# Attention of one batch moved beside the expert groups, and the first tiles scattered straight from SBUF

**Trace summary.** One profiled execution on the slowest core, in us unless ns is written; L12 is line 12 of the kernel. 1 busy time (PEld: TensorE's weight loads), 2 busy tenths in 40 slices (PEclk: granted clock), 3 DMA queues, 4 the chain that ended last, 5 costly groups with the idle time before them and its releaser, 6 DMA issues.

```text
span 1841.8 us, 27221 instructions
## 1 busy us (share of the span) xinstructions
PE 1158.8 (63%) x7656; PEld 938.6 (51%) x7656; DVE 896.5 (49%) x2467; ACT 545.0 (30%) x1081; POOL 1049.0 (57%) x1041
## 2 busy tenths in 40 slices
PE   1532244889998988644653585489899988880000
PEld 0322234777887877413342354377788777770000
DVE  2365353232335655576966755623233555553333
ACT  1322112343443433303131133144345433330000
POOL 2037777776017666177754777477700665536776
PEclk7665657999999999776875787699999998985555
DMA  9696997999999999543432443599998999984333
GB/s 392 261 346 236 382 345 246 351 398 347 308 322 356 360 335 333 198 140 106 143 115 86 140 154 126 192 328 356 361 319 313 344 348 350 324 292 131 113 112 104
DMA packets 175084, 484.08 MB, mean 263 GB/s; under 512 B 34464, under 2 KB 108640, under 8 KB 146144
## 3 DMA queue, kind: packets, MB, share of 16 engines
q1 hardware_dynamic: 110240, 222.24, 33.7%
q0 software_dynamic: 50880, 159.45, 25.0%
q10 hardware_dynamic: 13824, 100.67, 15.9%
HBM read 249.44 MB, written 232.78 MB: 262 GB/s over the span
## 4 chain that ended last, share of the span: by engine, by line
PE 31%; DMA 18%; POOL 16%; DVE 13%; issue 11%; SPq 8%; ACT 2%; POOLq 0%; DVEq 0%; ACTq 0%
PE bank L1005 11%; POOL gat L477 9%; DMA wdn<-in_w_dn_dram 9%; POOL z_sorted L460 7%; PE bank L1026 7%; SPq L339 6%; DMA e_out<-eo 5%; PE bank L990 4%; PE bank L1049 2%; DVE X L699 2%; DMA z_rows<-zr 2%; PE bank L1099 2%; PE bank L1068 1%; DMA gat<-e_out,idx 1%; DVE bn L719 1%
## 5 line engine op out<-in xcount | busy, mean ns | idle before, releaser
L477 POOL DMA_INDIRECT gat<-e_out,idx x512 | 528.7, 1033 | 470.1 <-issue 337.6
L460 POOL DMA_INDIRECT z_sorted<-gat,idx x512 | 510.0, 996 | 315.4 <-DVE idx L871 160.3
L1005 PE MATMUL bank<-wgu,zT 128*128 x3072 | 425.5, 296 | 14.7 <-DVE hid L677 9.4
L1005 PEld LDWEIGHTS bank<-wgu,zT 128*128 128x128 f32 x3072 | 388.1, 205 | 83.4 <-issue 83.4
L699 DVE SCALAR_TENSOR_TENSOR X<-gat,w,X 128x256 f32<-128x256 f32 x512 | 247.9, 484 | 156.3 <-DMA gat<-e_out,idx 142.0
L1026 PE MATMUL bank<-wdn,hT 64*128 64x256 f32 x1536 | 229.2, 418 | 90.2 <-DMA wdn<-in_w_dn_dram 50.3
L688 DVE COPY eo<-bank 128x512 f32<-128x512 f32 x192 | 132.7, 691 | 269.1 <-PE bank L1026 164.6
L520 ACT ACTIVATE zT<-bank 128x512 f32<-128x512 f32 x384 | 208.9, 596 | 75.5 <-PE bank L990 66.9
L990 PE MATMUL bank<-ident,rows 128*128 128x128 f32 x1536 | 203.5, 276 | 25.8 <-DMA rows<-z_sorted 24.7
L1026 PEld LDWEIGHTS bank<-wdn,hT 64*128 64x128 f32 x1536 | 141.1, 193 | 132.4 <-issue 115.7
L530 ACT ACTIVATE eo<-bank 128x512 f32<-128x512 f32 x192 | 114.7, 597 | 286.7 <-PE bank L1026 178.0
(11 more groups left out here) (142 smaller groups left out, 917.4 us busy)
## 6 DMA issues: line engine op xcount, KB each, us to landing
rows<-z_sorted ACTq DMA_DIRECT2D x96, 1024.0 KB
e_out<-eo SPq DMA_DIRECT2D x96, 1024.0 KB
wdn<-in_w_dn_dram SPq DMA_DIRECT2D x768, 64.0 KB
z_sorted<-eo POOLq DMA_DIRECT2D x12, 2048.0 KB, 37.0
z_sorted<-eo SPq DMA_DIRECT2D x12, 2048.0 KB, 24.3
z_rows<-zr SPq DMA_DIRECT2D x32, 256.0 KB, 3.2
gat<-z_rows SPq DMA_DIRECT2D x8, 1024.0 KB, 5.9
wgu<-in_w_gu_dram SPq DMA_DIRECT2D x8, 1024.0 KB, 16.3
```

The lines of the kernel that those rows point to most:

```text
L460: pool.indirect_dma_start(z_sorted[n % 2], bass.IndirectOffsetOnAxis(idx[:, n % 2, j, k:k + 1], 0), gat[:, j, :], None, bounds_check=last_ ...
L477: pool.indirect_dma_start(gat[:, slot * HALF_K + r, :], None, e_out[n % 2], bass.IndirectOffsetOnAxis(idx[:, n % 2, j, k:k + 1], 0), bound ...
L1005: mm = nc.tensor.matmul(bank[GU][:, j * P:(j + 1) * P], zT[:, j, kc, :], wgu[:, kc * P:][:, bass.ds(e[j], P)], start=(kc == 0), stop=(kc = ...
```

**Timings so far.**

| | before |
|---|---|
| time, median of 3 runs | 1831.74 us (1826.11 to 1842.98) |
| the profiled execution's own time | 1843.69 us |
| its span | 1841.8 us |
| TensorE busy | 1158.8 us (63%) |
| GpSimd busy | 1049.0 us (57%) |
| VectorE busy | 896.5 us (49%) |
| ScalarE busy | 545.0 us (30%) |
| DMA, whole span | 484.08 MB, 263 GB/s |

**Reference program.**

```python
x = x + 0.5 * ffn(layernorm(x))
x = x + attention(layernorm(x))
x = x + 0.5 * ffn(layernorm(x))

def attention(x):                       # x: 4 x 1024 x 256
    r = sigmoid(x @ Wr.T); k = x @ Wk.T; v = x @ Wv.T
    scale = exp(pos[:, None] * log(clip(sigmoid(decay), 1e-7))[None, :])
    out = r * cumsum(k * v / clip(scale, 1e-10), axis=1) * scale
    normed = (out - mean(out, (1, 2))) * rsqrt(var(out, (1, 2)) + 1e-5)
    return (normed * gn_weight + gn_bias) @ Wo.T

def ffn(h):                             # 64 experts, hidden 64, top 8 of each token
    shared = sigmoid(h @ gate) * ((silu(h @ Sg.T) * (h @ Su.T)) @ Sd.T)
    w, e = top_k(softmax(h @ router.T), 8); w = w / sum(w)
    return shared + sum_k w[k] * down[e[k]] @ (silu(G[e[k]] @ h) * (U[e[k]] @ h))
```

**Patch.** The steps of the attention of batch 0 come off the stage behind the groups and are put beside the last 21 groups of pass 1, one step or a few behind a group (`beside_steps`, `block_steps`); there they use two PSUM banks in turn, and buffers of the routing for their tiles and state. Pass 0 keeps its normalised tiles in `gat`, from where the scatter reads them, so it has no store to `z_rows` and no load from it; its two routings are interleaved (`first_routes`). Of the 32 adding steps of pass 1, 26 go beside batch 1 and the routing of pass 2, and 6 behind its slots; the first tiles of pass 2 for the scatter are loaded into `eo`. In the diff, cut to its core, `...` marks what is left out; it is mainly the same buffers' new shapes and names.

```diff
+EARLY = 26
+LEAD = 14
...
+def beside_steps(b):
+    yield 27, ("ln_a", b)
+    for c in range(2):
+        q = 28 + 7 * c
+        for i in range(2):
+            yield q + i - 4 * c, ("zn", b, c, i)
+            yield q + i + 1 - c, ("za", b, c, i)
+            yield q + i + 1 - c, ("za_out", b, c, i)
+        for m in range(KC):
+            yield q + 3 + 2 * m - c, ("kv", b, c, m)
+            yield q + 4 + 2 * m - c, ("r", b, c, m)
+    yield 41, ("gn_mean", b)
+    yield 42, ("gn_var", b)
+    for i in range(PAIRS):
+        yield 43 + i, ("wo", b, i)
+
...
 def attended_half(n):
     b = (n % 2) * HB
-    return (list(attend_steps(b)) + spread(list(attend_steps(b + 1)), list(route_steps(n, 0)))
+    return (([] if n == 2 else list(attend_steps(b))) + spread(list(attend_steps(b + 1)), list(route_steps(n, 0)))
             + list(route_steps(n, 1)))
 
 
-def block_steps(n, tiles):
+def first_routes():
+    first, second = list(route_steps(0, 0)), list(route_steps(0, 1))
+    ln, pairs, tail = first[:1], first[1:-2], first[-2:]
+    ln2, pairs2, tail2 = second[:1], second[1:-2], second[-2:]
+    return (ln + pairs[:3] + ln2 + pairs[3:PAIRS + 1] + pairs2[:1] + pairs[PAIRS + 1:PAIRS + 2] + tail[:1] + pairs2[1:2]
+            + pairs[PAIRS + 2:] + pairs2[2:3] + tail[1:] + pairs2[3:] + tail2)
...
+def block_steps(n, tiles, beside=()):
+    beside = sorted(beside, key=lambda x: x[0])
...
+        while beside and q - QUADS >= beside[0][0]:
+            yield beside.pop(0)[1]
     yield "end", n
     yield from tiles
 
 
 def schedule():
     for n in range(2):
-        yield from route_steps(n, 0)
-        yield from route_steps(n, 1)
+        if n:
+            yield from route_steps(n, 0)
+            yield from route_steps(n, 1)
+        else:
+            yield from first_routes()
         yield from slot_steps(n)
         yield from weight_steps(n)
     tiles = [[("tile", n, j, c) for j in range(HT_TILES) for c in range(2)] for n in range(PASSES)]
-    yield from block_steps(0, tiles[0])
+    yield from block_steps(0, tiles[0], beside_steps(0))
...
-    yield from spread(attended_half(2), tiles[1])
-    yield from slot_steps(2)
-    yield from spread(attended_half(3), list(weight_steps(2)))
+    second = ("zin", 2, 1)
+    yield from spread(attended_half(2) + [step for step in slot_steps(2) if step != second], tiles[1][:EARLY])
+    after = attended_half(3)
+    yield from spread(after[:LEAD], tiles[1][EARLY:])
+    yield second
+    yield from spread(after[LEAD:], list(weight_steps(2)))
...
+    def pick(b, bank):
+        if b:
+            return bank
+        turn[0] += 1
+        return (S0, S1)[turn[0] % 2]
+
     for step in schedule():
         kind = step[0]
         if kind == "za":
-            claim(step, (S0, S1, ZA, ZB)[2 * step[2] + step[3]])
+            claim(step, pick(step[1], (S0, S1, ZA, ZB)[2 * step[2] + step[3]]))
         elif kind == "kv":
-            claim(("k",) + step[1:], S0)
-            claim(("v",) + step[1:], S1)
+            claim(("k",) + step[1:], pick(step[1], S0))
+            claim(("v",) + step[1:], pick(step[1], S1))
...
+        def zTa(b, c):
+            return zT_rows[:, :, c * CH:(c + 1) * CH] if b else lm[:, :, :]
+
+        def state(b):
+            return st_rows if b else st_keys
+
+        def zra(b, i):
+            return eo[:, 1, 2 * i:2 * i + 2, :] if b else zr[:, i, :, :]
...
+        def scatter_from(n, j, z):
+            return eo[:, 0, j:z, :] if n == 2 and j < TILES else gat[:, j:z, :]
+
+        def routed(n, h, p):
+            if n:
+                return zr[:, p % 2, :, :]
+            return gat[:, h * TILES + 2 * p:h * TILES + 2 * p + 2, :]
...
-                    if s < PAIRS:
+                    if s < PAIRS and n:
...
-                    for p in range(2):
-                        sp.wait_ge(z_stored[p], GOLD * (n + 1) * HB * 2)
-                    if n % 2:
-                        for j in range(h * TILES, (h + 1) * TILES):
-                            sp.wait_ge(scattered[j], TOPK * GOLD * n)
-                    elif n:
-                        sp.wait_ge(combined, 2 * (n * HT_TILES - 1 + h))
-                    t = ((n % 2) * HB + h) * TILES
-                    sp.dma_start(gat[:, h * TILES:(h + 1) * TILES, :],
-                                 z_rows[t * P:(t + TILES) * P, :].rearrange("(t p) c -> p t c", p=P)).then_inc(z_back[h], GOLD)
+                    if n:
+                        for p in range(2):
+                            sp.wait_ge(z_stored[p], GOLD * n * HB * 2)
+                        if n % 2:
+                            for j in range(h * TILES, (h + 1) * TILES):
+                                sp.wait_ge(scattered[j], TOPK * GOLD * n)
+                        elif h == 0:
+                            sp.wait_ge(eo_out[0], GOLD * OCTS)
+                        if h or n % 2:
+                            sp.wait_ge(combined, 2 * (n // 2) * 2 * HT_TILES)
+                        t = ((n % 2) * HB + h) * TILES
+                        sp.dma_start(scatter_from(n, h * TILES, (h + 1) * TILES),
+                                     z_rows[t * P:(t + TILES) * P, :].rearrange("(t p) c -> p t c", p=P)).then_inc(z_back[h], GOLD)
...
-                        pool.wait_ge(z_back[j // TILES], GOLD * (n + 1))
+                        if n:
+                            pool.wait_ge(z_back[j // TILES], GOLD * n)
+                        else:
+                            pool.wait_ge(z_done[0], PAIRS * (j // TILES + 1))
                     for k in range(TOPK):
                         pool.indirect_dma_start(z_sorted[n % 2], bass.IndirectOffsetOnAxis(idx[:, n % 2, j, k:k + 1], 0),
-                                                gat[:, j, :], None, bounds_check=last_slot,
+                                                scatter_from(n, j, j + 1).rearrange("p a c -> p (a c)"), None, bounds_check=last_slot,
...
-                if kind == "za":
+                if kind == ("za" if step[1] else "zn"):
                     b, c, i = step[1:]
                     if (c, i) == (0, 0):
                         act.wait_ge(stats_done[1], b + 1)
                         if b == 0:
+                            for p in range(2):
+                                act.wait_ge(z_stored[p], GOLD * PAIRS)
+                        if b == 1:
                             act.wait_ge(eo_out[1], GOLD * OCTS)
```

More of the change, by code:

```diff
@@ L133, in bank_uses @@
 def bank_uses():
-    uses, taken, before = {}, [0] * 8, {}
+    uses, taken, before, turn = {}, [0] * 8, {}, [0]
     def claim(key, bank):
@@ L142, in bank_uses @@
         if kind == "za":
-            claim(step, (S0, S1, ZA, ZB)[2 * step[2] + step[3]])
+            claim(step, pick(step[1], (S0, S1, ZA, ZB)[2 * step[2] + step[3]]))
         elif kind == "kv":
-            claim(("k",) + step[1:], S0)
-            claim(("v",) + step[1:], S1)
+            claim(("k",) + step[1:], pick(step[1], S0))
+            claim(("v",) + step[1:], pick(step[1], S1))
         elif kind == "r":
-            claim(step, (ZA, ZB)[step[3]])
+            claim(step, pick(step[1], (ZA, ZB)[step[3]]))
         elif kind == "gn_mean":
-            claim(step, S1)
+            claim(step, pick(step[1], S1))
         elif kind == "gn_var":
-            claim(step, S0)
+            claim(step, pick(step[1], S0))
         elif kind == "wo":
-            claim(step, (S0, S1, ZA, ZB)[step[2]])
+            claim(step, pick(step[1], (S0, S1, ZA, ZB)[step[2]]))
         elif kind == "route":
@@ L195, in build @@
         bn6 = sb("bn6", [P, TILES, 6])
-        mv = sb("mv", [P, 2, TILES, 2])
+        mv = sb("mv", [P, 3, TILES, 2])
         ve = sb("ve", [P, TILES])
-        rstd = sb("rstd", [P, 2, TILES])
+        rstd = sb("rstd", [P, 3, TILES])
         newt_i = sb("newt_i", [P, TILES], I32)
         newt = sb("newt", [P, TILES])
-        shift = sb("shift", [P, 2, TILES])
-        th = sb("th", [P, TILES])
+        shift = sb("shift", [P, 3, TILES])
+        th = sb("th", [P, 2, TILES])
         th1 = sb("th1", [P, TILES])
@@ L206, in build @@
         s_hT = sb("s_hT", [I, 2 * P])
-        logit = sb("logit", [P, TILES, E])
+        lm = sb("lm", [P, KC, CH])
+        logit = lm[:, 0, :].rearrange("p (t e) -> p t e", t=TILES)
         row_max = sb("row_max", [P, TILES])
@@ L211, in build @@
         rtot = sb("rtot", [P, HT_TILES])
-        sel = sb("sel", [P, HT_TILES, E])
-        mask = sb("mask", [P, HT_TILES, E], BF16)
-        key = sb("key", [P, HT_TILES, E])
+        ks = sb("ks", [P, 2, HT_TILES, E])
+        key, sel = ks[:, 0, :, :], ks[:, 1, :, :]
+        mask = lm[:, 1, :].bitcast(BF16).rearrange("p (t e) -> p t e", t=HT_TILES)
         key8 = sb("key8", [P, HT_TILES, TOPK])
@@ L255, in build @@
         e_out = [nc.dram_tensor(f"e_out{h}", (SLOTS, D), F32).ap() for h in range(2)]
-        zTa = rows[:, 0, :, :].rearrange("p j c -> p (j c)").rearrange("p (k t) -> p k t", k=KC)
```

(68 more changed lines are left out.)

**Estimate beforehand.** Three stretches were taken to count: the start, the last groups of pass 1 and the attention stage behind them. -30 - 47 + 30 = -47 us, from 1832 to about 1786 us, range 1745 to 1826 us.

**Outcome.** The edit saved 3.3% of the run time.

The kernel with the change takes 1771.09 us (median; 1763.58 to 1784.34) against 1833.45 us (1826.11 to 1842.98): a ratio of 0.9665, with a 95% interval of 0.9581 to 0.9748. It is 62 us faster, where 47 were forecast.

A forecast was written before the change was run, and what follows sets the result against it.

The forecast's parts named there:

- 30 us won at the start: Start, first routing: without the DRAM trip and with interleaved routings, blocks begin 30 us earlier, not the full 38.
- 47 in the attention stage: Stage behind the groups: 47 us shorter, since batch 0 alone takes 797 to 845 us there.
- 30 lost in the groups: Last groups of pass 1: 28.8 us of TensorE charged nearly in full plus a little for waits, 30 us longer.
- the first scatter wait until 90 us: Start: first scatter at about 90 us instead of 120.1, held by the zero fill and weight loads sharing the DMA engines.
- the 38.1 us that its store takes in the chain: First routing: the chain loses 38.1 us to the normalised tiles' trip to DRAM, beside the zero fill; not all won.
- The stronger fear: Groups: each of 21 steps adds some 5 us, 105 in all; about 1870 us; slower by over 1% had chance 0.07.
- The stretch from 680 to 790 us: Last groups of pass 1: TensorE busy 83.2 of 110 us, so 28.8 us more would just fill it.

**Why the prediction was right, and which of its terms were off.**

- **The time is inside the range and on the forecast side.** It rested on three terms: 30 us won at the start, 47 in the attention stage, 30 lost in the groups. The sum was right to 15 us. In the profiles the start came out at 43.5 us won, the stage at 43.8 won and the groups of passes 0 and 1 at 21.5 lost; behind the stage, where the forecast had no term, the profile after is 14 us shorter. Of the three terms the start had the wrong size and the stage, in part, the wrong source.
- **Main cause: the earlier start.** The new start alone, with everything else as before, takes 0.973 of the time before (0.9678 to 0.9783): 50 of the 62 us by the ratios. In the profile the first expert matmul comes 41 us earlier (258.9 against 300.0). With the old start put back and everything else changed the ratio is 0.9864 (0.9817 to 0.9911), so taking the new start away costs 37 us of the 62. Added alone or taken away alone, it is the largest part.
- **The start was mis-sized, 30 us where 43 came.** The prediction let the first scatter wait until 90 us, because the weight loads would share the DMA engines with the zero fill and so delay it. This step failed. The loads took little from the fill: between 10 and 60 us their queue had 8.2% of the DMA engines' time, where the loads and stores on the same queue had 8.0% before. The slowest part of the fill landed 63.8 us behind its issue instead of 62.8, and in both kernels the fill was through at about 74 us. The transfers of the fill, before and after (duration of the issue in ns, first and last issue in us; us from issue to landing):

```profile
L321 POOL DMA_DIRECT2D z_sorted<-eo x12: 531/533/745, 4.6 to 10.6; - x12
DMA to landing us min/median/max: 10.9/37.0/62.8
```

```profile
L387 POOL DMA_DIRECT2D z_sorted<-eo x12: 531/531/745, 4.6 to 10.6; - x12
DMA to landing us min/median/max: 11.0/37.1/63.8
```

The full DMA engines between 70 and 80 us are for the most part loads of tokens and weights, which run once the fill is through. The scatter went out at 77.5 us, and what it waited for was its slots from VectorE, ready at 76.7. It came only about 3 us behind the fill, so a still shorter routing could win little more there. The prediction also gave the interleaving of the two routings no time of its own. With the routings in sequence the first scatter went out at 88.3 us, so the interleaving is worth 10.8 us; with the old start put back it went out at 120.6, so the trip through DRAM is worth 32.3, not the 38.1 us that its store takes in the chain.

- **Why the trip was so long.** Before, a store of 256 KB went out at 16.3 us, beside the 25 MB of the fill, with the DMA engines full, and landed 38.1 us later; ScalarE waited 34.1 us in all for it and the store ahead of it. Such stores take 3.2 us in the median over the whole run. The Trainium skill ("DMA: Bandwidth & Descriptors", section "Queues, rings and completion order") says that each DMA engine takes turns between the queues that it has work for, a packet at a time. The trace agrees: between 15 and 55 us the fill's queue (q0) and the queue of the stores (q1) moved nearly the same number of packets, but 15.91 MB against 1.16 (packets, MB, share of the engines):

```profile
q0 software_dynamic: 1085, 15.91, 92.9%
q1 hardware_dynamic: 1082, 1.16, 8.1%
```

A load of 512 KB issued on the stores' queue at 6.1 us landed only at 34.7. How much of the 38.1 us is due to this load ahead of the store, no run separates.

- **The groups grew nearly as forecast, and for the reason given.** The prediction charged 30 us for the attention among the last 21 groups: TensorE's own time, in order, and a little for waits. Those groups, up to the first gather behind them, took 109.0 us with the attention put back behind them and 136.5 us with it among them: 27.5 us more, for 27.4 us more of busy TensorE (94.3 to 121.7). With the matmuls for k, v and r done twice they took 160.7 us. The stronger fear, that every step adds a whole round of three engines, did not come about: a step adds 1.7 us for four matmuls and 3.4 us for eight. Against the kernel before the growth is only 16.8 us, as its own last 21 groups took 119.7 us, with more waits for transfers than the kernels with the new start have there without the attention (107.0 and 109.0). The stretch from 680 to 790 us from which the prediction read 26.8 us of idle time also reached past the last group, whose expert matmuls start at 757.6 us.
- **The attention stage: 44 us shorter, close to the 47, but only 38 by the moved attention.** The prediction gave the whole length of batch 0's attention to the move. The stage took 403.6 us with the attention put back and all else as after, and 365.4 with it moved. The other 6 to 9 us (409.2 before and 412.2 with the new start alone, to 403.6) came with the 26 and 6 adding steps and the load of the tiles into `eo`, which the prediction did not price. That the two together come so close to the 47 is luck. What holds the stage up now is mostly GpSimd: its 128 gathers and 128 scatters, one each 1.3 us, run almost without a break from 749 to 1101 us, and take some 330 us of that by themselves (256 times 1.29). VectorE's own list is almost as long, with the slots of pass 3 written at 1098.8 us, 5 us before the last scatter of pass 2 lands. That GpSimd took the missing 9 us was not tried. The chain of waits in that stage, after and before:

```profile
by line: POOL z_sorted L532 36.2%; issue 18.6%; POOL gat L549 14.2%; DVE X L777 7.1%; DMA gat<-e_out,idx 1.8%; PE bank L1177 1.8%; DVE bn L797 1.5%; DVE X L872 1.0%; PE bank L1163 0.9%; DVE ks L900 0.9%; DVE rows L825 0.7%; DVE X L860 0.7%;
```

```profile
by line: PE bank L1049 10.3%; DVE X L699 8.2%; issue 8.0%; POOL gat L477 7.3%; PE bank L1068 6.6%; PE bank L1099 5.1%; DVE bn L719 4.5%; PE bank L1085 2.6%; ACT rows L568 2.3%; DMA gat<-e_out,idx 1.9%; PE bank L1078 1.9%; DVE rows L747 1.9%
```

- **So the part of the change that gave it its name is worth little.** Moving the attention took 38 us out of one stage and put 28 into the last 21 groups. With the attention put back the ratio to before is 0.969 (0.9603 to 0.9777), against 0.9665 (0.9581 to 0.9748) for the whole change; the times do not tell the two apart.
- **What stays open.** The split and the move together are worth 12 us on top of the new start (0.973 to 0.9665), but 25 us with the old start (0.9864, clear of the noise). How this is shared between the two is within the spread of the runs. In the profile with the old start put back, 15 of its 22 us against before lie behind the first expert matmul of pass 2, where the steps are the same in all the kernels; no run shows why.

**What to carry to other kernels.**

Before work is moved out of a stage, ask which engine would bound that stage next, and count that engine's own issue time: here GpSimd's own 330 us of a stage of 365 leave little more to win. Work put beside a loop that one engine nearly fills costs that engine's time in full, so what it takes from one stage it mostly pays in the other. Look for small stores that the first steps wait for while a bulk fill keeps the DMA engines full: here taking one such trip away brought the first scatter forward by 32 us.

**What was not expected of the hardware.**

Groups are held up for some microseconds now and then, and not in the same places from kernel to kernel. Before, three of the last 21 groups came 9.1 to 11.0 us behind the one ahead of them, and TensorE waited 9.3 us there for down weights. After, no group but the one with the norm's small matmuls (11.1 us) took over 7.6 us, and TensorE waited for no weight transfer. It does not take the attention for this: with it put back behind them none of them took over 7.7 us, and with the new start alone one took 8.5 us. In the groups of passes 2 and 3, with no attention beside them, seven took 8.5 to 10.6 us after the change too. What decides where such waits fall stays open.

The granted clock was 0.97 in the last 21 groups, and 0.78 in the attention of batch 0 when it stood behind them. The mean of one of its matmuls for k, v and r is 610 ns among the groups and 673 ns in the stage behind. These rows of TensorE show it, in the last groups after and in the attention of batch 0 before (count, busy us and mean ns, idle before):

```profile
L1127 PE MATMUL bank<-lm,wa 128*128 128x512 f32 x48 | 22.7, 610 | 0.0
```

```profile
L1049 PE MATMUL bank<-rows,wa 128*128 128x512 f32 x36 | 18.6, 673 | 13.5 <-DVE rows L742 13.5
```

These means count matmuls that overlap, with modelled ends; by the spacing of the groups one such matmul adds 0.43 us.
